# Output product on quarter-array tiles, and layer 1's way back on two row tiles

## The diff under test

The output product: a unit was 256 pixels of each half of a stripe, all 192 channels, in three matmuls (two with 128 output channels on a row tile each, one for the last 64 channels on 112 rows, with zeros in its weights). It is now one 64-channel part of a whole stripe: four matmuls of 512 columns on the four quarters of the array, 96 units an image in place of 128, and one add of 128x1024 in place of two. `x1_out` holds the channels in three parts of 64, with the two halves of the stripe on the partition halves; loads and stores go in two DMAs each in place of three. A point "F" weighs 2 and a point "mid" or "end" 5 in the spread of the units; before, all points weighed the same.
Layer 1's way back: `basis` for it is block diagonal in two blocks of 64. Each of the six matmuls on 128 rows with 128 columns becomes two on 64 rows with 64 columns, on the two row tiles, into two PSUM banks; the add reads them in another order.

```diff
@@ -355,7 +355,7 @@
         recs = k.sbuf(st, "x1_recs", [P, PARTS, GPI // 2, 6])
         y_ps = k.psum(st, "ps_y", [P, 2, 512])
         z_ps = k.psum(st, "ps_z", [P, 2, 512])
-        o_ps = k.psum(st, "ps_o", [P, 4, PX])
+        o_ps = k.psum(st, "ps_o", [P, 2, 512])
         loaded = [k.sem(f"p_loaded{s}") for s in range(SLOTS)]
         stored = [k.sem(f"p_stored{s}") for s in range(SLOTS)]
         tiled = k.sem("p_tiled")
@@ -454,9 +454,11 @@
                     for b in range(2):
                         for h in range(PARTS):
                             at_z = (b * PARTS + h) * P
-                            out = o_ps[:, h, :].rearrange("o (y t b x) -> o b t y x", y=PATCH, t=2, b=2)[:, b]
-                            ins = nc.tensor.matmul(out, z_sb[:, at % 2, at_z:at_z + P], k.basis[:, 1, :],
-                                                   start=True, stop=True)
+                            for t in range(2):
+                                rows = slice(t * 64, t * 64 + 64)
+                                out = o_ps[:, t, h * P:(h + 1) * P].rearrange("o (y b x) -> o b y x", y=PATCH, b=2)[:, b]
+                                ins = nc.tensor.matmul(out, z_sb[rows, at % 2, at_z:at_z + P],
+                                                       k.basis[rows, 1, t * 64:t * 64 + 64], start=True, stop=True)
                     ins.then_inc(o_made, 1)
                 pe.wait_ge(norm.chain, AT_SCALED)
@@ -548,8 +550,10 @@
                 def add_x(n, g, at):
                     dve.wait_ge(o_made, n * GPI + g + 1 + O_MADE)
                     slot, q = at // GPP % SLOTS, at % GPP
-                    part = xt[:, slot].rearrange("c h (y x) -> c h y x", y=PATCH)[:, :, :, q * WIDE:(q + 1) * WIDE]
-                    nc.vector.tensor_tensor(part, o_ps[:, 0:PARTS, :].rearrange("c h (y x) -> c h y x", y=PATCH), part,
+                    rows = xt[:, slot].rearrange("c h (y x) -> c (h y) x", y=PATCH)[:, :, q * WIDE:(q + 1) * WIDE]
+                    part = rows.rearrange("c r (t x) -> c r t x", t=2)
+                    made = o_ps[:, :, 0:PARTS * P].rearrange("c t (r x) -> c r t x", r=PARTS * PATCH)
+                    nc.vector.tensor_tensor(part, made, part,
                                             ALU.add).then_inc(o_added, 1)
                 def measure(n, g, at, record):
@@ -685,10 +689,9 @@
                 sp.wait_ge(cleared, 1)
                 for s in range(2):
                     rows = slice(s * 64, s * 64 + C1)
-                    sp.dma_start(k.w2_low[rows, :], d["conv2_w_t"][:, 0:P]).then_inc(placed, 16)
-                    sp.dma_start(k.w2_high[rows, s * 64:(s + 1) * 64], d["conv2_w_t"][:, P:C]).then_inc(placed, 16)
+                    sp.dma_start(k.w2[rows, :, :], d["conv2_w_t"].rearrange("i (h o) -> i h o", h=PARTS)).then_inc(placed, 16)
                     sp.dma_start(conv0_b[s * 64:s * 64 + C0, :], col("conv_0_b")).then_inc(placed, 16)
-                sp.wait_ge(placed, 96)
+                sp.wait_ge(placed, 64)
             @block.vector
             def _(dve):
...
@@ -828,8 +830,7 @@
 N_MIX = N_R + N_F
 F0 = N_R
 ROUNDS = STRIPES
-UNITS = 4
-N_OUT = STRIPES * UNITS
+N_OUT = STRIPES * PARTS
 RING = 12
 F_GROUPS = ((0, 10), (10, 17), (17, 26), (26, 34), (34, 42), (42, 49))
 M_GROUPS = ((0, 9), (9, 17), (17, 25), (25, 33), (33, 41), (41, 49))
@@ -848,8 +849,12 @@
             order += [("mid", i), ("end", i)]
         if g == R_DONE:
             order += [("F", j) for j in range(*F_GROUPS[g + 1])]
-    total = len(order)
-    return {point: (p * N_OUT // total, (p + 1) * N_OUT // total) for p, point in enumerate(order)}
+    share = {"F": 2, "mid": 5, "end": 5}
+    total, done, points = sum(share[p] for p, _ in order), 0, {}
+    for p, i in order:
+        points[p, i] = (done * N_OUT // total, (done + share[p]) * N_OUT // total)
+        done += share[p]
+    return points
 def stores_of_waves():
@@ -911,9 +916,8 @@
         v_r = take(16, 4).rearrange("p (s r y) -> p s r y", s=2, r=2)
         o_f = take(20, 4).rearrange("p (s b x) -> p s b x", s=2, b=2)
         o_r = take(24, 4).rearrange("p (s b x) -> p s b x", s=2, b=2)
-        x_low = k.sbuf(st, "x1_low", [P, 2, SPX])
-        x_high = k.sbuf(st, "x1_high", [P, 2, HALF])
-        br = k.sbuf(st, "branches", [P, 2, HALF])
+        x_out = k.sbuf(st, "x1_out", [P, 2, PARTS, HALF])
+        br = k.sbuf(st, "branches", [P, 2, 2, HALF // 2])
         ps = k.psum(st, "ps", [P, 8, 512])
         f_ps = ps[:, 0:2, :]
         mix_ps = ps[:, 2:4, :].rearrange("p s (r x) -> p s r x", r=2)
@@ -942,9 +946,8 @@
         chain_a, chain_phase, chain_turn = sem("chain_a"), sem("chain_phase"), sem("chain_turn")
         x1v = d["x1"].rearrange("n (h c) (s r) w -> n s c h (r w)", h=PARTS, r=PATCH // 2)
-        low_v = lambda name: d[name].rearrange("n c (s r) w -> n s c (r w)", r=PATCH)
-        high_v = lambda name: d[name].rearrange("n c (s r) w -> n s c (r w)", r=PATCH // 2)
-        rv = d["r"].rearrange("n c (s r) w -> n s c (r w)", r=PATCH // 2)
+        out_v = lambda name: d[name].rearrange("n (h c) (s b r) w -> n s b c h (r w)", h=PARTS, b=2, r=4)
+        rv = d["r"].rearrange("n c (s b a r) w -> n s a c b (r w)", b=2, a=2, r=2)
         r_rows = d["r"].rearrange("n c (b y) x -> n c y b x", b=2)
         w_f = d["w_f"].rearrange("n v c f -> n (v c) f")
         w_r = d["w_r"].rearrange("n v c f -> n (v c) f")
@@ -989,19 +992,16 @@
                 def load_out(m, s):
                     slot, turn = s % 2, m * (STRIPES // 2) + s // 2
-                    need(sp, o_out[slot], turn * 48)
-                    sp.dma_start(x_low[:, slot, :], low_v("x1")[m, s, 0:P]).then_inc(o_in[slot], 16)
+                    need(sp, o_out[slot], turn * 32)
+                    for b in range(2):
+                        sp.dma_start(x_out[b * 64:(b + 1) * 64, slot], out_v("x1")[m, s, b]).then_inc(o_in[slot], 16)
                     if s == 0:
                         for b in range(2):
                             sp.wait_ge(r0_out[b], (m + 1) * (ROUNDS // 2 * 32))
                             sp.wait_ge(f_out[b], (m + 1) * (C0 // 2 * 16))
                             sp.wait_ge(r_out[b], (m + 1) * (C0 // 2 * 16))
-                    if m == 0 and s == 0:
-                        sp.wait_ge(cleared, 2)
                     for half in range(2):
-                        sp.dma_start(x_high[half * 64:(half + 1) * 64, slot, :],
-                                     high_v("x1")[m, s * 2 + half, P:C]).then_inc(o_in[slot], 16)
-                        sp.dma_start(br[half * 64:half * 64 + C1, slot, :], rv[m, s * 2 + half]).then_inc(o_in[slot], 16)
+                        sp.dma_start(br[half * 64:half * 64 + C1, slot], rv[m, s, half]).then_inc(o_in[slot], 16)
                 for n in range(NB + 1):
                     for i in range(2):
...
@@ -1055,17 +1054,15 @@
                 def store_out(m, s):
                     slot = s % 2
-                    pool.wait_ge(o_summed, m * N_OUT + s * UNITS + UNITS)
-                    pool.dma_start(low_v("out")[m, s, 0:P], x_low[:, slot, :]).then_inc(o_out[slot], 16)
-                    for half in range(2):
-                        pool.dma_start(high_v("out")[m, s * 2 + half, P:C],
-                                       x_high[half * 64:(half + 1) * 64, slot, :]).then_inc(o_out[slot], 16)
+                    pool.wait_ge(o_summed, m * N_OUT + s * PARTS + PARTS)
+                    for b in range(2):
+                        pool.dma_start(out_v("out")[m, s, b], x_out[b * 64:(b + 1) * 64, slot]).then_inc(o_out[slot], 16)
                 def outs(n, point):
                     if n > 0:
                         for u in range(*POINTS[point]):
-                            if u % UNITS == UNITS - 1:
-                                store_out(n - 1, u // UNITS)
+                            if u % PARTS == PARTS - 1:
+                                store_out(n - 1, u // PARTS)
                 for n in range(NB + 1):
                     for i in range(ROUNDS):
...
@@ -1190,18 +1187,19 @@
                 def out_unit(m, u):
-                    s, t = u // UNITS, u % UNITS
-                    slot, at = s % 2, t * SIDE
-                    if t == 0:
-                        pe.wait_ge(o_in[slot], (m * (STRIPES // 2) + s // 2 + 1) * 80)
+                    s, h = u // PARTS, u % PARTS
+                    slot = s % 2
+                    if h == 0:
+                        pe.wait_ge(o_in[slot], (m * (STRIPES // 2) + s // 2 + 1) * 64)
                     need(pe, o_summed, m * N_OUT + u)
                     if u == 0:
                         pe.wait_ge(ir_moved, (m + 1) * 32)
                     for half in range(2):
-                        rows = slice(half * 64, half * 64 + C1)
-                        mm(out_ps[:, half, 0:SIDE], k.w2_low[rows, :], br[rows, slot, at:at + SIDE], start=True, stop=True)
```

(25 more changed lines are left out.)

## What the kernel has to compute

```python
# x: [4, 192, 256, 256]
x = x + L0(group_norm(x))     # 1x1 conv 192 -> 192, then per 8x8 patch: rfft2, times filter, irfft2
x = x + L1(group_norm(x))
def L1(x):
    x1 = conv1x1(x, conv1_w)                       # 192 -> 48 channels
    x_0, x_05, x_1 = x1[:, :16], x1[:, 16:32], x1[:, 32:]
    x_0o  = conv1x1(x_0, conv_0_w, conv_0_b)
    ifrft = abs(frft2d(mixed(frft2d(x_05)), -0.5)) # magnitude and phase are mixed over channels
    x_1o  = irfft2(mixed(rfft2(x_1)))
    return conv1x1(concat([x_0o, ifrft, x_1o]), conv2_w)   # 48 -> 192: the output product
```

## The kernel as it stood

| what | before |
|---|---|
| time, median of 3 runs (lowest to highest) | 7897.17 us (7886.09 to 7905.02) |
| the profiled execution: time, span | 7903.66 us, 7901.9 us |
| TensorE (PE) busy, mean granted clock | 6711.1 us (85%), 0.912 |
| VectorE (DVE), ScalarE (ACT) busy | 4043.6 us (51%), 2398.8 us (30%) |
| add of the unit, low part 128x512 (L1546) and high part 128x256 (L1548) | 689 ns and 415 ns, 512 of each |
| layer 1: windows with PE at its work | about 200 to 2600 us; most of these 100 us windows have PE at 90 to 100% and clock 1.00 |
| DMA share of the windows from 200 to 2000 us | 0.81 to 0.97 |
| mixing of image 0, no units beside it | about 2880 to 3510 us |
| mixing of images 1, 2, 3, with 128 units each | about 3810 to 4740, 5050 to 6010 and 6310 to 7230 us |
| PE in the windows of these three | 68 to 97% busy, clock 0.73 to 1.00 |
| units of image 3 at the end | about 7400 to 7890 us, clock 0.50, DMA share 0.66 to 0.79 |

### Its profile

The page is one execution under the profiler, slowest core; times in us unless marked ns, Lnnn a source line. Parts: engine busy times, 40 slices in busy tenths (PEclk is TensorE's granted clock), DMA queues, the critical chain, the costliest instruction groups (busy, mean ns, idle before and its releaser), DMA issues. The chain is left out here.

```text
span 7901.9 us, 102252 instructions
## 1 busy us (share of the span) xinstructions
PE 6711.1 (85%) x38982; PEld 4136.8 (52%) x38982; DVE 4043.6 (51%) x7455; ACT 2398.8 (30%) x4658; POOL 590.8 (7%) x1070
## 2 busy tenths in 40 slices
PE   0899999999999569999888799878889978888765
PEld 0677777777777334554444454443544434454322
DVE  6678788788666316651354452163543144554222
ACT  0344444444444124432233222223222223222000
POOL 0000000000000010001010011100001100001111
PEclk9999999999999789999898899988989989899755
DMA  7989899899787670029463359653548933444677
GB/s 273 250 234 274 222 266 277 224 265 272 164 176 153 160 169 22 18 74 259 130 185 96 119 161 257 171 155 100 161 124 241 241 116 103 145 153 145 191 233 214
DMA packets 284468, 1420.95 MB, mean 180 GB/s; under 512 B 40532, under 2 KB 41332, under 8 KB 185588
## 3 DMA queue, kind: packets, MB, share of 16 engines
q1 hardware_dynamic: 196480, 960.32, 47.7%
q0 software_dynamic: 86720, 453.05, 16.9%
q10 hardware_dynamic: 820, 1.33, 0.0%
HBM read 911.23 MB, written 503.32 MB: 179 GB/s over the span
## 5 line engine op out<-in xcount | busy, mean ns | idle before, releaser
L435 PE MATMUL ps_y<-w_proj,x_tiles 64*128 64x192 f32 x12288 | 1144.8, 333 | 34.7 <-ACT x_tiles L503 31.7
L435 PEld LDWEIGHTS ps_y<-w_proj,x_tiles 64*128 64x128 f32 x12288 | 993.9, 188 | 97.5 <-issue 35.9
L1202 PE MATMUL ps<-branches,w_conv_low 48*128 48x256 f32 x2048 | 470.9, 545 | 624.5 <-DVE x_high L1548 538.5
L458 PEld LDWEIGHTS ps_o<-basis,z_basis 128*128 128x128 f32 x6144 | 737.7, 194 | 312.3 <-issue 310.1
L458 PE MATMUL ps_o<-basis,z_basis 128*128 128x128 f32 x6144 | 835.7, 287 | 2.4 <-DVE x_rows L552 2.4
L514 ACT ACTIVATE y_px<-ps_y 128x768 f32<-128x768 f32 x512 | 414.7, 810 | 1347.6 <-PE ps_y L435 1347.6
L1546 DVE TENSOR_TENSOR x_low<-ps,x_low 128x512 f32<-128x512 f32 x512 | 352.7, 689 | 714.6 <-PE ps L1203 714.6
L1202 PEld LDWEIGHTS ps<-branches,w_conv_low 48*128 48x128 f32 x2048 | 197.0, 234 | 939.7 <-DVE x_high L1548 615.4
L503 ACT ACTIVATE x_tiles<-x_rows,minus_mean 128x256 f32<-128x256 f32 x1536 | 662.5, 497 | 29.4 <-DMA x_rows<-x 29.4
L544 DVE TENSOR_TENSOR z_basis<-ps_z,gain 128x768 f32<-128x768 f32 x512 | 486.9, 951 | 345.0 <-PE ps_z L447 317.7
L1454 DVE TENSOR_TENSOR squares<-squares 128x256 f32<-128x256 f32 x196 | 83.2, 425 | 1080.0 <-ACT squares L1349 1080.0
(11 more groups left out here) (161 smaller groups left out, 7892.2 us busy)
## 6 DMA issues: line engine op xcount, KB each, us to landing
x_rows<-x SPq DMA_DIRECT2D x128, 1536.0 KB, 17.0
x<-x_rows SPq DMA_DIRECT2D x128, 1536.0 KB, 15.9
plane<-x SPq DMA_DIRECT2D x256, 768.0 KB, 11.3
stat_ring<-x POOLq DMA_DIRECT2D x96, 1536.0 KB, 15.0
x_low<-x SPq DMA_DIRECT2D x128, 1024.0 KB, 5.4
out<-x_low POOLq DMA_DIRECT2D x128, 1024.0 KB, 4.3
x_high<-x SPq DMA_DIRECT2D x256, 256.0 KB, 7.0
out<-x_high POOLq DMA_DIRECT2D x256, 256.0 KB, 5.1
```

The source lines that it names most:

```text
L435: ins = nc.tensor.matmul(y_ps[:, i, t * C:(t + 1) * C], xr[rows, slot, h, t * P:(t + 1) * P], k.w_proj[rows, n, h, :], start=(h == 0), sto ...
L458: ins = nc.tensor.matmul(out, z_sb[:, at % 2, at_z:at_z + P], k.basis[:, 1, :], start=True, stop=True)
L1202: mm(out_ps[:, half, 0:SIDE], k.w2_low[rows, :], br[rows, slot, at:at + SIDE], start=True, stop=True)
```

## On the chip

The edit saved 5.8% of the run time.

The changed kernel takes 7434.45 us (median of 4 runs, 7426.93 to 7444.72), the kernel before 7895.08 us beside it. The ratio is 0.9417, with a 95% interval from 0.94 to 0.9435. The profiled execution has a span of 7442.9 us, 459.0 us less than before.

| stage, from its first to its last matmul | before, us | after, us | difference |
|---|---|---|---|
| layer 1, until its last way back | 2382.4 | 2331.9 | -50.5 |
| mixing of image 0, no units beside it | 572.0 | 572.8 | +0.8 |
| mixing of images 1, 2, 3 with their units | 915.7, 912.5, 913.5 | 775.6, 772.7, 775.0 | -418.4 |
| tail: the units of image 3 | 480.2 | 491.9 | +11.7 |

The account below looks back on a forecast made before the run. TensorE was taken to bound the kernel wherever the change acts, its idle time mostly a wait for VectorE. Savings of about 420 us (interleaved product), 55 us (tail) and 40 us (layer 1) led to 7380 us, range 7250 to 7540.

Parts of the forecast that it names:

- The interleaved product: Output product units in the mixing of images 1 to 3: three images save about 420 us.
- the units' cost: Mixing time beyond image 0's: some 300 us an image before, put at 160 us after the change.
- The matmul term: Output product on TensorE: 96 x 1.07 = 103 us an image in place of 128 x 1.86 = 238 us.
- The tail: Units of image 3 at half clock: a stripe takes 13.6 us instead of 15.6 us, 32 save about 55 us.
- a slot's turnaround: In the tail: 17.2 us, assumed to stay while three units take 10 us in place of 14.
- Layer 1: Way back: if pairs of loads go together, loads bound it at about 1.4 us; 40 us saved.
- the forecast's way to 8010 us: Layer 1's way back: row tiles' loads one after another, 2.84 us, losing 630 us; chance of slower 0.06.

## Afterwards

### Why the time was predicted right, and some of its reasons wrong

The forecast was 7380 us with a range from 7250 to 7540; 7434 us lies in it. The main cause of the gain is that most units of the output product no longer stand behind the column products. The weighted spread alone, on the kernel before with its old matmuls, took 7458 us in place of 7899 us. The new form of the product is a second way to part of the same gain: without the weights, the new form and layer 1's part together took 7543 us. It adds nothing to the first way: with the spread and layer 1's part but without the new form the kernel took 7415 us, with it 7434 us, a loss at the edge of what the runs tell. The 54 us by which the forecast was low come from the tail, which missed its term by 67 us, less some 10 us that layer 1's stage gave beyond its own.

**The interleaved product: 420 us forecast, 418.4 us measured, for a reason that was only half right.** The forecast took the units' cost as what the mixing of images 1 to 3 takes beyond that of image 0, which has none: 300 us an image before, 160 us after. From first to last matmul these are 344 us (915.7 less 572.0) and 203 us (775.6 less 572.8). Both were some 43 us low, so that the difference is right is luck. The forecast began with TensorE's matmul time, 238 us an image down to 103 us, and named the waits for VectorE second. TensorE's time in the mixing of image 1, in us (where matmuls of two lines run at once, their time stands in both and is taken off as "twice"; the rest is what is left of the stretch):

| kernel | stretch | unit's matmuls | other matmuls | twice | waits for VectorE | waits for DMA | rest | clock |
|---|---|---|---|---|---|---|---|---|
| before | 915.7 | 214.2 | 590.1 | 36.5 | 142.9 | 2.1 | 2.9 | 0.89 |
| whole change | 775.6 | 119.6 | 569.8 | 11.1 | 30.7 | 62.6 | 4.0 | 0.92 |
| whole change, spread even | 801.6 | 121.6 | 577.2 | 10.5 | 90.0 | 17.2 | 6.1 | 0.93 |
| before with the weighted spread | 764.4 | 192.3 | 549.3 | 34.3 | 50.9 | 4.0 | 2.2 | 0.95 |

The matmul term was mis-sized by some 40 us: a unit between the column and mixing products took 1.67 us before (214.2 / 128) where the forecast had 1.86 us from an average that held the half-clock tail, and 1.25 us after (119.6 / 96) where it had 1.07 us. The waits for VectorE are the larger term, 112 us. And the forecast had no term for the waits for DMA, which grew by 60 us.

**Why the two ways do not add up.** In the kernel before a unit behind a column closed a circle: unit, column, ScalarE, VectorE's magnitude, VectorE's add, next unit, 10.68 us a turn for 3.52 us of column and some 1.2 us of unit at full clock. In the mixing of image 1, 42 units stood behind columns and waited 131.7 us for VectorE; the 86 others waited 11.1 us. Moving most of the 42 elsewhere opens the circle: with the weighted spread alone the waits for VectorE fall by 92 us, and TensorE's busy time falls by 60 us for the same matmuls, at a granted clock of 0.95 in place of 0.89. The old matmuls then cost 73 us more than the new ones, 192.3 against 119.6 us, of which 23 us run at the same time as other lines' matmuls. But with the new ones TensorE waits 59 us more for DMA, and its other matmuls take 20 us more, at a granted clock of 0.92 in place of 0.95; it waits 20 us less for VectorE. The sum, with the rest, is 11 us in favour of the old form. The forecast counted both gains and guessed their sum; the spread with the old form had not been thought of as a rival at all.

**The tail: 55 us forecast, 11.7 us lost.** The forecast's own terms, 15.6 us a stripe down to 13.6 us for 32 stripes, give 64 us and not 55. The step that failed was that a slot's turnaround, from the last add of a stripe to the first product of the next in the same slot, would stay while the work of a stripe falls from 14 to 10 us; the forecast gave no reason for it. The work fell as forecast (3.34 us a unit, three units). The turnaround rose from 16.4 us in the mean to 21.4 us. In the packets of the trace this falls into two parts. The first is a queue: with less work between them, the store of one slot meets the load of the other, and its first data moves 3.5 us after its issue in place of 1.1 us, when that load ends. That is 2.4 us of the 5.0 us; how much of it comes from the shorter work and how much from the slower load, no run tells. The second is slower moving: the store of a stripe took 5.6 us from its first packet to its last in place of 4.8 us, and the load 9.5 us in place of 8.2 us. That is 2.2 us; the load also begins 0.4 us later.

The slower moving is most likely that of transfers that reach 64 partitions in place of 128; for the changed kernel itself this is inferred. Cutting the old 128-partition transfers in two of 64, with the old product and the weighted spread, raised the share of the DMA engines in the tail from 0.76 at 228 GB/s to 0.82 at 200 GB/s, the packets of 8 KB from 329 to 520 ns (stores) and from 379 to 578 ns (loads), the tail from 480.3 to 548.0 us and the kernel from 7458 to 7659 us. Smaller pieces without that cut left the kernel within 0.3% (7907 us). The Trainium skill says in SBUF — State Buffer, "Can I just issue two DMAs to hit both halves?", that only one transfer over all 128 partitions reaches all of the memory's ports, and that two on the halves come to little more than one; these packet times agree in direction. That the changed kernel itself would gain with transfers over 128 partitions was not shown: the one attempt put a dimension of 2 first and took 9946 us.

**Layer 1: 40 us forecast, 50.5 us in its stage.** By the runs with and without its new way back, both with the spread and the old product, it is worth 43 us (7458 to 7415 us). Loads on two row tiles do go together: 24 loads of 64 rows took the 1.42 us that 12 of 128 rows had taken. That settles the forecast's way to 8010 us, which needed them one after another; its sum had kept the 40 us gained in layer 1 beside the 630 us lost there, and without them comes to some 8050 us. The pitch of the groups fell by 0.195 us, from 4.492 to 4.297 us, which for 511 of them would be 100 us; half of it was lost, in stretches where a group takes longer than the pitch: the excess over the pitch rose from 85 us over the four images to 134 us. It rose in groups at a granted clock below 0.95, from 57 us in 18 groups to 114 us in 26; in all others it fell from 28 to 20 us. Why more groups fell to that clock stays open.

### What to carry to other kernels

Before making an interleaved piece of work cheaper, look at where it stands: a piece that goes through two in-order engines with one buffer ties them together at each place, and where the second engine is behind, each place costs a turn of the circle (10.68 us here for under 5 us of work). Placing fewer of them where that engine is behind took a few lines and gave 441 us alone, and a cheaper piece on top of it gave nothing. When a tile is laid out anew for TensorE, count what its transfers become and what they will meet: here the transfers in halves of 64 partitions moved more slowly, one slot's store came to wait for the other slot's load, and in the tail the two together took back what the matmuls had saved.

### What was not expected of the hardware

Transfers over 64 partitions kept the DMA engines longer for the same bytes. In the tail the weighted kernel had a DMA share of 0.76 at 228 GB/s, and with its 1024 KB transfers cut in halves of 64 partitions 0.82 at 200 GB/s: 0.33 and 0.41 of the engines for 100 GB/s. The changed kernel, with fewer transfers, had 0.86 at 223 GB/s, 0.39. Pieces half as long, on 128 partitions, had 0.77 at 223 GB/s, 0.35. With the halves a store packet of 8 KB took 520 ns in place of 329 ns.

A transfer over all 128 partitions whose address pattern began with a dimension of 2 was far worse than two of 64: the tail took 1217 us in place of 491.9 us, at 91 GB/s, with two load packets under way at once for 67% of it.

On TensorE, the weight loads of two row tiles overlapped fully: 24 loads of 64x128 in 1.42 us, and 12 of 128x128 in 1.42 us. With 64 columns to stream behind each, the loads fill the stage (1.42 us of loads, 1.38 us until the next projection begins), and halving the columns gave 0.16 us of 1.54 us.
